# A normalised feature set to one carries the second network's first biases, and its low parts are taken from PSUM

## The diff under test

After the last normalisation the 128 features of a token sum to zero, so feature 0 equals minus the sum of the others. The row of weights that belongs to feature 0 is subtracted from every other row of the router's first and the experts' first weights, its own row is replaced by the bias, and feature 0 of the normalised tile is a constant one, written once by GpSimd; the normalisation writes features 1 to 127 only. With the bias in the product, `f1_lo1` becomes max(PSUM, 0) - hi in one VectorE instruction and ScalarE's `f1_relu1` pieces go. `p1_lo` moves from GpSimd to VectorE, reads PSUM, and `p1_full` goes; TensorE's turns for the flip bank wait for `lo_ready` in its place. The start gets more loads (the broadcast row, the bias one element at a time, the other rows), and two subtractions on VectorE.

```diff
@@ -35,19 +35,19 @@
     (1, "f0_down1"), (1, "f0_down2"), (2, "g1_row"), (1, "f0_up5"), (1, "f0_down3"), (2, "g1_score"),
     (1, "f0_up6"), (1, "f0_up7"), (3, "p1_turn"), (1, "f0_down4")]
 ACT_ORDER = [
-    (1, "p0_hi"), (1, "p0_full"), (4, "f1_relu1_1"), (4, "f1_relu2_0"), (4, "f1_relu1_2"),
-    (4, "f1_hi1_2"), (0, "g0_normed_t"), (4, "f1_relu2_1"), (4, "f1_relu1_3"),
-    (4, "f1_hi1_3"), (4, "f1_relu2_2"), (4, "f1_relu1_4"), (4, "f1_hi1_4"),
-    (0, "g0_values"), (4, "f1_relu2_3"), (4, "f1_relu1_5"), (1, "p0_spread"),
-    (4, "f1_hi1_5"), (4, "f1_relu2_4"), (3, "p1_hi"), (3, "p1_full"), (1, "f0_hi0"),
+    (1, "p0_hi"), (1, "p0_full"), (4, "f1_relu2_0"),
+    (4, "f1_hi1_2"), (0, "g0_normed_t"), (4, "f1_relu2_1"),
+    (4, "f1_hi1_3"), (4, "f1_relu2_2"), (4, "f1_hi1_4"),
+    (0, "g0_values"), (4, "f1_relu2_3"), (1, "p0_spread"),
+    (4, "f1_hi1_5"), (4, "f1_relu2_4"), (3, "p1_hi"), (1, "f0_hi0"),
     (0, "g0_softmax"), (4, "f1_relu2_5"), (3, "p1_hidden"), (1, "f0_hi1"), (0, "g0_probs_t"),
     (1, "f0_hi2"), (0, "g0_relu"), (3, "p1_exps"),
     (2, "g1_normed_t"), (3, "p1_exp_next"), (4, "f1_sum"), (3, "p1_exp_gap"), (2, "g1_values"),
     (1, "f0_hi3"), (1, "f0_hi4"), (1, "f0_hi5"), (1, "f0_hi6"), (3, "p1_spread"), (1, "f0_hi7"),
-    (2, "g1_softmax"), (3, "f1_relu1_0"), (1, "t0_sum"), (2, "g1_probs_t"), (3, "f1_hi1_0"),
+    (2, "g1_softmax"), (1, "t0_sum"), (2, "g1_probs_t"), (3, "f1_hi1_0"),
     (3, "f1_hi1_1")]
 DVE_ORDER = [
-    (1, "g0_scores"), (1, "g0_leaky"), (5, "f1_gated_4"), (5, "f1_lo1_5"), (3, "g1_stats"),
+    (1, "g0_scores"), (4, "p1_lo"), (1, "g0_leaky"), (5, "f1_gated_4"), (5, "f1_lo1_5"), (3, "g1_stats"),
     (3, "g1_aggregate"), (3, "g1_mask"), (2, "f0_lo0"), (1, "g0_row_rcp"), (5, "f1_gated_5"),
     (3, "g1_apply"), (2, "f0_lo1"), (4, "p1_route0"), (4, "p1_route1"), (4, "p1_route2"),
     (4, "p1_route3"), (4, "p1_route4"), (4, "p1_route5"), (4, "p1_route6"), (4, "p1_route7"),
...
@@ -65,7 +65,7 @@
 POOL_ORDER = [
     (3, "g1_parts"), (4, "p1_parts"), (1, "p0_rstd"), (1, "p0_apply"), (4, "f1_hold"), (0, "g0_rstd"),
     (0, "g0_apply"), (1, "p0_lo"), (0, "g0_parts"), (3, "p1_rstd"),
-    (1, "f0_hold"), (3, "p1_lo"), (2, "g1_rstd"),
+    (1, "f0_hold"), (2, "g1_rstd"),
     (2, "g1_bias"), (0, "g0_add")]
...
-        rt1_b = sb("rt1_b", [P, 1])
         rt2 = sb("rt2", [P, E1])
         rt2_b = sb("rt2_b", [P, E1])
-        b1_f1 = sb("b1_f1", [P, E1])
         b2_f1 = sb("b2_f1", [P, E1])
 
         split_sources = {
             "w1_f0": (CH * P, f0_w1), "w2_f0": (CH * P, f0_w2.rearrange("(c p) d -> p c d", p=P)),
-            "rt1": (R1, f1_router1), "w1_f1": (E1 * P, f1_w1), "w2_f1": (E1 * P, f1_w2),
-            }
+            "rt1": (R1, f1_router1), "w1_f1": (E1 * P, f1_w1), "w2_f1": (E1 * P, f1_w2)}
+        moved = {"rt1": (f1_router1, f1_router1_b), "w1_f1": (f1_w1, f1_b1)}
+        first_row = {name: sb(f"{name}_first_row", [P, split_sources[name][0]]) for name in moved}
...
+                for name, (src, bias) in moved.items():
+                    cols = split_sources[name][0]
+                    sp.dma_start(first_row[name][1:P, :], src[0, :].partition_broadcast(P - 1))\
+                        .then_inc(weights_in, 16)
+                    sp.dma_start(raw[name][0:1, :].rearrange("o (e h) -> o e h", h=bias.shape[0]),
+                                 bias.rearrange("h e -> e h").unsqueeze(0), allow_slow_non_contiguous=True)\
+                        .then_inc(weights_in, 16)
+                    sp.dma_start(raw[name][1:P, :], src[1:P, :]).then_inc(weights_in, 16)
                 for name, (_, src) in split_sources.items():
+                    if name in moved:
+                        continue
...
+            nc.gpsimd.memset(norm["p1"]["normed"][:, :, 0:1], 1.0)
+            for name in moved:
+                nc.gpsimd.memset(first_row[name][0:1, :], 0.0)
...
-            def low_part(p):
-                def piece(g):
-
-                    pool.wait_ge(p["hi_ready"], g + 1)
-                    pool.wait_ge(p["full_ready"], g + 1)
-                    nc.gpsimd.tensor_tensor(p["lo"][:, :], p["full"][:, :], p["hi"][:, :].bitcast(F32),
-                                            ALU.subtract).then_inc(p["lo_ready"], 1)
-                return piece
-
-            pieces = {"p0_lo": low_part(p0), "p1_lo": low_part(p1), "f1_hold": hold_x3,
+            def p0_lo(g):
+
+                pool.wait_ge(p0["hi_ready"], g + 1)
+                pool.wait_ge(p0["full_ready"], g + 1)
+                nc.gpsimd.tensor_tensor(p0["lo"][:, :], p0["full"][:, :], p0["hi"][:, :].bitcast(F32),
+                                        ALU.subtract).then_inc(p0["lo_ready"], 1)
+
+            pieces = {"p0_lo": p0_lo, "f1_hold": hold_x3,
...
-            def p_full(k, p):
-                def piece(g):
-
-                    act.wait_ge(norm[k]["flipped"], g + 1)
-                    earlier(act, p["lo_ready"], g)
-                    if p is p0:
-                        earlier(act, p0["logits_done"], g)
-                    nc.scalar.activation(p["full"][:, :], flip_bank[:, :], ACT.Copy)\
-                        .then_inc(p["full_ready"], 1)
-                return piece
+            def p0_full(g):
+
+                act.wait_ge(norm["p0"]["flipped"], g + 1)
+                earlier(act, p0["lo_ready"], g)
+                earlier(act, p0["logits_done"], g)
+                nc.scalar.activation(p0["full"][:, :], flip_bank[:, :], ACT.Copy)\
+                    .then_inc(p0["full_ready"], 1)
...
-            def f1_relu1(e):
-                def piece(g):
-                    act.wait_ge(f1["up_done"], nth(g, e, E1))
-                    if e >= 2:
-                        act.wait_ge(f1["lo1_ready"], nth(g, e - 2, E1))
-                    else:
-                        earlier(act, f1["lo1_ready"], g, 1, E1 - 2 + e, E1)
-                    nc.scalar.activation(f1["relu1"][e % 2][:, :], f1_up_bank[e][:, :], ACT.Relu,
-                                         bias=b1_f1[:, e:e + 1]).then_inc(f1["relu1_ready"], 1)
-                return piece
-
             def f1_hi1(e):
                 def piece(g):
                     act.wait_ge(f1["up_done"], nth(g, e, E1))
@@ -679,8 +676,8 @@
                         act.wait_ge(f1["mid_done"], nth(g, e - 2, E1))
                     else:
                         earlier(act, f1["mid_done"], g, 1, E1 - 2 + e, E1)
-                    nc.scalar.activation(f1["hi1"][e % 2][:, :], f1_up_bank[e][:, :], ACT.Relu,
-                                         bias=b1_f1[:, e:e + 1]).then_inc(f1["hi1_ready"], 1)
+                    nc.scalar.activation(f1["hi1"][e % 2][:, :], f1_up_bank[e][:, :], ACT.Relu)\
+                        .then_inc(f1["hi1_ready"], 1)
...
+                        dve.wait_ge(fills_done, 1)
+                        V.tensor_tensor(raw[name][:, :], raw[name][:, :], first_row[name][:, :],
+                                        ALU.subtract).then_inc(row_moved, 1)
+                        dve.wait_ge(row_moved, list(moved).index(name) + 1)
...
+                    first = 1 if k == "p1" else 0
                     for b in range(GB):
-                        last = V.tensor_scalar(q["normed"][:, b, :], q["src"][:, b, :],
+                        last = V.tensor_scalar(q["normed"][:, b, first:D], q["src"][:, b, first:D],
                                                q["mean_var"][:, b, 0:1], q["rstd"][:, b:b + 1],
                                                ALU.subtract, ALU.mult)
...
-                    dve.wait_ge(f1["relu1_ready"], nth(g, e, E1))
                     dve.wait_ge(f1["hi1_ready"], nth(g, e, E1))
-                    V.tensor_tensor(f1["lo1"][e % 2][:, :], f1["relu1"][e % 2][:, :],
-                                    f1["hi1"][e % 2][:, :].bitcast(F32), ALU.subtract)\
-                        .then_inc(f1["lo1_ready"], 1)
+                    V.scalar_tensor_tensor(f1["lo1"][e % 2][:, :], f1_up_bank[e][:, :], 0.0,
+                                           f1["hi1"][e % 2][:, :].bitcast(F32), ALU.max,
+                                           ALU.subtract).then_inc(f1["lo1_ready"], 1)
...
+            def p1_lo(g):
+                dve.wait_ge(p1["hi_ready"], g + 1)
+                V.tensor_tensor(p1["lo"][:, :], flip_bank[:, :], p1["hi"][:, :].bitcast(F32),
+                                ALU.subtract).then_inc(p1["lo_ready"], 1)
...
-                "g0_flip_probs": [[(p1["full_ready"], -3, 0, 1),
+                "g0_flip_probs": [[(p1["lo_ready"], -3, 0, 1),
...
-                             (p1["full_ready"], -1, 0, 1),
+                             (p1["lo_ready"], -1, 0, 1),
```

More of the change, by code:

```diff
@@ L173, in four_layer_kernel @@
                 var_eps=sb(f"{k}_var_eps", [P, GB]), rstd=sb(f"{k}_rstd", [P, GB]),
-                normed=sb(f"{k}_normed", [P, GB, D]), centred=sb(f"{k}_centred", [P, GB, D]),
+                normed=sb(f"{k}_normed", [P, GB, D]),
```

(30 more changed lines are left out.)

## What the kernel has to compute

```python
def _layernorm(x, axis=-1, eps=1e-05):
    m = jnp.mean(x, axis=axis, keepdims=True)
    v = jnp.var(x, axis=axis, keepdims=True)
    return (x - m) / jnp.sqrt(v + eps)
...
    def _L1_ffn_ref(features, router_w1, router_b1, router_w2, router_b2, expert_w1, expert_b1, ...):
        rh = jax.nn.relu(features @ router_w1 + router_b1)
        expert_logits = jax.nn.softmax(rh @ router_w2 + router_b2, axis=-1)
        top_w, top_i = jax.lax.top_k(expert_logits, TOP_K)
        routing_weights = jax.nn.softmax(top_w, axis=-1)
        h1 = jax.nn.relu(jnp.einsum('bsd,edh->bseh', features, expert_w1) + expert_b1)
        h2 = jax.nn.relu(jnp.einsum('bseh,ehf->bsef', h1, expert_w2) + expert_b2)
        expert_out = jnp.einsum('bsef,efo->bseo', h2, expert_w3) + expert_b3
        ...
    x = x + _L0_gnn_ref(_layernorm(x, axis=-1), adj, L0_gnn_W, L0_gnn_a)
    x = x + _L0_ffn_ref(_layernorm(x, axis=-1), L0_ffn_router_w, ...)
    x = x + _L1_gnn_ref(_layernorm(x, axis=-1), adj, L1_gnn_W, L1_gnn_a, L1_gnn_bias)
    x = x + _L1_ffn_ref(_layernorm(x, axis=-1), L1_ffn_router_w1, L1_ffn_router_b1, ...)
```

## Baseline

| | |
|---|---|
| time, median of 3 | 1518.82 us (1516.44 to 1519.09) |
| profiled execution | 1516.46 us, span 1514.4 us |
| TensorE matmul busy | 1346.3 us, 89% |
| VectorE busy | 1246.0 us, 82% |
| ScalarE busy | 936.5 us, 62% |
| GpSimd busy | 648.5 us, 43% |
| granted TensorE clock, mean | 0.991 |
| L1022, VectorE, `f_lo` from two SBUF tiles, x192 | 211.5 us, mean 1102 ns |
| L1006, VectorE, `f_lo` with PSUM as one source, x256 | 171.9 us, mean 681 ns |
| L671, ScalarE, `f_relu` (relu1), x192 | 132.3 us, mean 689 ns |
| L519, GpSimd, `p_lo`, x64 | 81.9 us, mean 1280 ns |
| from 400 to 1200 us: TensorE, VectorE busy | 749.90, 698.85 of 800 us |

### Profiler output for the unedited kernel

One profiled execution on the slowest core, in us unless ns is written; L12 is line 12 of the kernel. 1 busy time (PEld: TensorE's weight loads), 2 busy tenths in 40 slices (PEclk: granted clock), 3 DMA queues, 4 the chain that ended last, 5 costly groups with the idle time before them and its releaser, 6 DMA issues.

```text
span 1514.4 us, 27655 instructions
## 1 busy us (share of the span) xinstructions
PE 1346.3 (89%) x6820; PEld 954.6 (63%) x6820; DVE 1246.0 (82%) x3782; ACT 936.5 (62%) x2113; POOL 648.5 (43%) x977
## 2 busy tenths in 40 slices
PE   2588999999999999999999999999999999999876
PEld 1456666667666666666666666666666766666543
DVE  5568888888888888888888889888888988887653
ACT  1245666666666766666666666667666666666544
POOL 3445444445444444544444454444444443443120
PEclk9989999999999999999999999999999999999999
DMA  3100000000000000000000000000000000000000
GB/s 114 35 22 22 28 22 22 18 23 28 28 28 21 28 14 21 28 28 28 21 28 14 21 28 28 28 21 28 14 21 28 28 28 21 28 14 8 15 8 14
DMA packets 72399, 37.71 MB, mean 25 GB/s; under 512 B 3889, under 2 KB 71601, under 8 KB 72369
## 3 DMA queue, kind: packets, MB, share of 16 engines
q1 hardware_dynamic: 71360, 37.04, 8.2%
q10 hardware_dynamic: 1008, 0.33, 0.1%
HBM read 28.97 MB, written 8.39 MB: 25 GB/s over the span
## 4 chain that ended last, share of the span: by engine, by line
PE 63%; DVE 21%; issue 9%; ACT 3%; POOL 1%; DVEq 1%; SPq 1%; DMA 0%; ACTq 0%; POOLq 0%
PE out_bank L1354 8%; PE hid_bank L1091 7%; PE hid_bank L1093 7%; PE hid_bank L1092 7%; DVE f_lo L1022 6%; PE out_bank L1091 4%; PE out_bank L1093 4%; PE out_bank L1092 4%; DVE f_gated L1035 4%; PE hid_bank L1292 3%; PE value_bank L1187 3%; PE gate_bank L1341 2%; DVE g_scores L846 2%; PE value_bank L1233 2%; DVE x L885 2%
## 5 line engine op out<-in xcount | busy, mean ns | idle before, releaser
L693 ACT ACTIVATE f_relu<-hid_bank,b_f 128x512 f32<-128x512 f32 x192 | 132.3, 689 | 219.0 <-PE hid_bank L1093 218.9
L1091 PE MATMUL hid_bank<-p_hi,w_f_hi 128*128 128x512 f32 x448 | 230.6, 515 | 1.4 <-ACT p_spread L646 1.4
L655 ACT ACTIVATE f_hi<-hid_bank 128x512 fp32r<-128x512 f32 x256 | 153.3, 599 | 121.5 <-PE hid_bank L1093 93.8
L1035 DVE TENSOR_TENSOR f_gated<-f_relu,gate_bank 128x512 f32<-128x512 f32 x192 | 130.8, 681 | 118.5 <-PE out_bank L1354 107.7
L1022 DVE TENSOR_TENSOR f_lo<-f_relu,f_hi 128x512 fp32r<-128x512 f32 x192 | 211.5, 1102 | 10.1 <-ACT f_hi L682 9.6
L1354 PE MATMUL out_bank<-f_gated,w_full 128*128 128x512 f32 x384 | 193.7, 600 | 0.6 <-DVE f_gated L1035 0.6
L519 POOL TENSOR_TENSOR p_lo<-p_full,p_hi 128x512 fp32r<-128x512 f32 x64 | 81.9, 1280 | 243.6 <-ACT p_full L613 243.6
L1006 DVE SCALAR_TENSOR_TENSOR f_lo<-hid_bank,f_hi 128x512 fp32r<-128x512 f32 x256 | 171.9, 681 | 8.9 <-ACT f_hi L655 5.6
L1093 PE MATMUL hid_bank<-p_hi,w_f_lo 128*128 128x512 f32 x448 | 178.9, 399 | 0.0
L1092 PE MATMUL hid_bank<-p_lo,w_f_hi 128*128 128x512 f32 x448 | 177.8, 397 | 0.0
L671 ACT ACTIVATE f_relu<-hid_bank,b_f 128x512 f32<-128x512 f32 x192 | 132.3, 689 | 2.3 <-PE hid_bank L1093 1.7
(11 more groups left out here) (155 smaller groups left out, 3334.6 us busy)
## 6 DMA issues: line engine op xcount, KB each, us to landing
g_adj<-in_adj SPq DMA_DIRECT2D x64, 256.0 KB, 3.1
x<-in_x SPq DMA_DIRECT2D x32, 256.0 KB, 2.9
out_x<-x SPq DMA_DIRECT2D x32, 256.0 KB, 2.3
w_f_raw<-in_f_w SPq DMA_DIRECT2D x2, 512.0 KB, 6.0
w_f_raw<-in_f_w SPq DMA_DIRECT2D x2, 384.0 KB, 6.9
b_f_raw<-in_f_b SPq DMA_DIRECT2D x1, 512.0 KB, 3.4
pick_f<-in_gate_pick SPq DMA_DIRECT2D x1, 384.0 KB, 4.2
w_full<-in_f_w SPq DMA_DIRECT2D x1, 384.0 KB, 4.8
```

Of the source, the lines that this page charges most:

```text
L655: nc.scalar.activation(f0["hi"][c % 3][:, :], f0_bank[c][:, :], ACT.Relu)\
L693: nc.scalar.activation(f1["relu2"][e % 2][:, :], f1_mid_bank[e][:, :], ACT.Relu, bias=b2_f1[:, e:e + 1])\
L1035: V.tensor_tensor(f1["gated"][e % 2][:, :], f1["relu2"][e % 2][:, :], gate_bank[:, :], ALU.mult).then_inc(f1["gated_ready"], 1)
L1091: M(bank[:, :], hi[w][:, cols], x_hi[:, :], start=start, stop=False)
```

## A guess before measuring

TensorE was taken as the steady-state bound, about 44.0 us per group of four graphs. Savings of 9 us in full steps and 4 us in ramp and tail, less 2 us setup, gave 1518.8 - 11 = 1508 us, range 1486 to 1526.

## Timing with the edit

Slower: a run takes 1.5% more time than it did.

The kernel after the change takes 1541.29 us (median of 4 runs, 1539.98 to 1542.33) against 1518.62 us (median of 4 runs, 1516.44 to 1519.09): ratio 1.0152, 95% interval 1.0134 to 1.0169. It is slower by 22.7 us.

The account below looks back on a forecast made before the run.

Parts of the forecast that it names:

- the added setup may cost 2 us: At the start: a bias load element by element and two subtractions may cost 2 us, an estimate.
- The low parts from PSUM: On VectorE: six low parts a group read PSUM, costing 0.68 us each instead of 1.1 us on average.
- the gate wait of 0.35 us: TensorE's wait at 723.29, following from the neighbour of the slow low part, was to vanish, saving 0.35 us.
- The stall that gives part back: VectorE behind the scores stalls 1.1 us for `p_hi`; the last low part ends later, giving back 0.74 us a group.
- the 1.05 us forecast: Steady state: TensorE's waits of 0.70 us on a low part and 0.35 us at the gate vanish, 1.05 us a group.
- 9 us saved in the loop: Steady state: 0.3 us a group saved over about 28 full steps, 9 us.
- 4 us in the ramp and the tail: Ramp and tail, where little other work hides these chains: may give 4 us, an estimate.
- The slower side that was named: Stall at `p1_lo` costs 1.5 us a group; with longer setup near 1534 us; slower by over 0.2% had chance 0.17.
- The faster rival: VectorE's stall stays hidden, full 1.05 us a group saved, about 1485 us; no separate chance given.

## Afterwards

### Why the prediction was wrong

**The main cause of the measured outcome.** The kernel became 22.7 us slower because the weights arrive 38.3 us later (57.4 us instead of 19.1 us), and the whole pipeline starts behind them. The store of the first group of graphs is issued 41.0 us later, and the rest of the run gains only 17.2 us. Four new loads have 127 rows, 889 KB together, because row 0 is left out for the bias. While they run, the DMA engines move 20 to 23 GB/s at a busy share of 0.07 to 0.08, little more than one of the 16 engines. With 128 rows in each of them, and the bias still loaded one element at a time, the weights landed at 21.7 us and the kernel took 1505.4 us instead of 1541.3 us. With 112 and 15 rows in place of 127 it took 1506.8 us, so it is neither the first partition nor the amount. In the kernel before the change, one load cut into its first row and its other 127 rows (381 KB) cost 13.8 us.

The Trainium skill states the rule in "DMA: Bandwidth & Descriptors", section "Why a DMA increments its semaphore by 16 and not by 1": a load is spread over the largest number of engines up to 16 that divides the slowest dimension of both its source and its destination, which makes 127 partitions one engine. The runs here agree: 127 rows showed a DMA share of 0.07 to 0.08, and 112 and 15 rows landed in 23.2 us what 127 rows landed in 57.4 us.

**The step that failed: "the added setup may cost 2 us".** The prediction took it as an estimate and rested it on no row. It named the bias load element by element and two subtractions as the cost. The bias load was indeed about 2 us: with the bias as one contiguous run the weights landed at 55.4 us and the kernel took 1539.6 us. The 127-row loads beside it were not priced at all, and the start lost 41.0 us, 38.3 us of it until the weights landed. Their bytes were doubled too, by the broadcast row, but bytes alone are cheap here: at the 237 GB/s that the kernel before reaches from 12 to 20 us, 889 KB would take about 4 us (estimate).

**The low parts from PSUM: right.** The six low parts of a group that are now read from PSUM (the matmuls' accumulator memory) take 0.68 us each, where the mean had been 1.1 us and three of the six took 1.55 to 1.73 us in the step read. TensorE's wait of 0.7 us on the first of them is gone, and so is the gate wait of 0.35 us that followed from its neighbour. The long ones read two tiles in SBUF (the on-chip memory) while GpSimd worked on 512-element tiles, as here before the change:

```profile
720.80 1.28 POOL L519 TENSOR_TENSOR p_lo<-p_full,p_hi 128x512 fp32r<-128x512 f32 x1
720.90 1.73 DVE L1022 TENSOR_TENSOR f_lo<-f_relu,f_hi 128x512 fp32r<-128x512 f32 x1
```

Three without such a neighbour took 0.67 to 0.68 us in the same step. After the change such neighbours do not lengthen it (the mean of all 192 is 681 ns):

```profile
753.19 1.04 POOL L451 TENSOR_TENSOR g_normed<-g_centred,g_rstd 128x512 f32<-128x512 f32 x1
753.84 0.69 DVE L1023 SCALAR_TENSOR_TENSOR f_lo<-hid_bank,f_hi 128x512 fp32r<-128x512 f32 x1
```

The Trainium skill gives the reason in "GPSIMD Engine Reference", section "Specifications": VectorE instructions with two SBUF inputs contend with GpSimd. The traces agree, but no run here took GpSimd's work away alone.

**The stall that gives part back: size right, the wait in part elsewhere.** The prediction had VectorE stall 1.1 us behind the attention scores, because the router's low part that was moved there waits for its high part, and had TensorE's last middle product come 0.74 us later. The trace has 1.09 us, and from the gated product before the stall to that matmul 7.05 us instead of 6.33 us, 0.72 us more. It had TensorE wait on the last low part; but that wait is 0.21 us where it had been 0.30 us, and 0.65 us of new wait stands just ahead of it, on the gated product that is also behind the stall. The rest of the period shrank by 1.32 us instead of the 1.05 us forecast, so 0.60 us a group remained instead of 0.3 us. TensorE's waits for VectorE fell by 0.38 us a group, near the forecast; the other 0.2 us is not explained. Placing the router's low part behind the last low part of the experts, in a kernel with 128 rows and a contiguous bias, made the period 1.04 us shorter, and the kernel took 1472.2 us instead of 1503.8 us.

**The sum.** The forecast was 9 us saved in the loop, 4 us in the ramp and the tail, and 2 us lost in the setup; measured were 17.2 us saved behind the first store and 41.0 us lost ahead of it. With 128 rows and a contiguous bias the change gives 1503.8 us, within 5 us of the 1508 us predicted, but part of that nearness is luck. The rest behind the first store gained 18.6 us, of which 28 groups at 0.63 us are 17.6 us, twice the 9 us forecast, and the start lost 5.5 us where the ramp had been expected to gain. The too small gain of the loop and the hoped-for gain of the ramp nearly cancelled. The slower side that was named, a stall of 1.5 us a group ending near 1534 us, did not occur, and it lay outside the range given; the slower side came another way. The faster rival, 1.05 us a group, adds up to 1487 us with its own 2 us of setup, not to 1485 us.

**What stays open.** With 128 rows and a contiguous bias the first store is still 5.5 us later than before, of which 1.0 us is the landing of the weights. The two subtractions and the two copies of the bias row take another 2.0 us of VectorE. The scores just ahead of the first stall start 2.1 us late (122.72 us against 120.59 us), and the next ones, behind a stall of 1.20 us, 5.2 us late (143.28 us against 138.03 us). So more than half of the delay arises around the first stall. With the router's low part moved, the first store was 3.2 us late instead of 5.5 us. How the delay divides further was not tested. Nor is it known where the 0.2 us of the period comes from that no wait shows.

### What to carry to other kernels

Price every load of a change by its number of rows, not only by its bytes. Leaving out one row of 128 can cost more than a whole steady-state gain, and it is cheaper to load all 128 rows and overwrite one afterwards on an engine. Look at the first wait for weights in the trace whenever a change touches the setup, since a single semaphore for all loads and fixed engine orders pass a late load on to everything. When an instruction is moved to another engine's order, compare the end of the piece ahead of it with the end of its own input. Here placing it three pieces later avoided 1.1 us of stall a group and brought 2.1% of the time.

### What the runs showed of the hardware that was not expected

A slow load need not show as a slow issue of its own. In the kernel before with one load cut, the issue of the 127-row load took 0.23 us, and the next issue, a load of all 128 rows, took 8.55 us. After the change the bias issue took 7.83 us, and 7.82 us as one contiguous run. The 127-row load of the expert weights took 12.30 us to issue behind the bias load by single elements and 0.25 us behind the contiguous one, and then the three loads behind it took the longer. The time stands at issues behind the load that causes it, so the longest bar in the queue can name the wrong instruction.

The 896 single elements of the two bias loads cost 1.6 to 2.1 us of landing time: 57.4 against 55.4 us behind the 127-row loads, and 21.7 against 20.1 us with full rows.
